# A four-layer graph network: segments' ends and message network as one program, and the sort's scatters spread anew

**Profiler page.** The page is one execution under the profiler, slowest core; times in us unless marked ns, Lnnn a source line. Parts: engine busy times, 40 slices in busy tenths (PEclk is TensorE's granted clock), DMA queues, the critical chain, the costliest instruction groups (busy, mean ns, idle before and its releaser), DMA issues. The chain is left out here.

```text
span 6278.6 us, 73473 instructions
## 1 busy us (share of the span) xinstructions
PE 2850.0 (45%) x17919; PEld 2269.6 (36%) x17920; DVE 3737.8 (60%) x6918; ACT 1705.9 (27%) x5068; POOL 3457.5 (55%) x3350
## 2 busy tenths in 40 slices
PE   5545678333333334467614434434431344443442
PEld 2334555233333333345413334334331333333332
DVE  6445434255556566354626777777672767767767
ACT  0345000011111111000003344354340335435434
POOL 4775455655556563445364666666515566566561
PEclk7656889566666666678855555555555555555555
DMA  5200920455556554400021111111111111111110
GB/s 108 51 1 0 270 72 1 128 156 170 166 162 179 163 174 139 149 4 1 9 46 44 39 42 38 39 42 38 34 20 43 40 38 39 41 38 39 41 31 13
DMA packets 481592, 446.76 MB, mean 71 GB/s; under 512 B 123994, under 2 KB 428445, under 8 KB 480940
## 3 DMA queue, kind: packets, MB, share of 16 engines
q1 hardware_dynamic: 226490, 202.24, 11.9%
q0 software_dynamic: 116768, 136.51, 9.3%
q10 hardware_dynamic: 138066, 104.78, 5.7%
HBM read 306.93 MB, written 136.34 MB: 71 GB/s over the span
## 5 line engine op out<-in xcount | busy, mean ns | idle before, releaser
L2448 POOL DMA_INDIRECT tg<-tab_d,tail_ids x1632 | 1711.3, 1049 | 1148.8 <-DVEq L2767 609.4
L1630 POOL DMA_INDIRECT xg<-tab_d,src_i x784 | 768.8, 981 | 520.6 <-DVEq L1755 265.0
L2473 PE MATMUL hr<-near_table,near_hot 128*128 x4896 | 662.1, 276 | 798.3 <-issue 409.9
L2481 PE MATMUL acc<-msg,sum_hot 128*96 128x65 f32 x3264 | 561.2, 364 | 978.1 <-ACT msg L2555 788.0
L2481 PEld LDWEIGHTS acc<-msg,sum_hot 128*96 128x96 f32 x3264 | 536.1, 277 | 1002.2 <-issue 1002.1
L2473 PEld LDWEIGHTS hr<-near_table,near_hot 128*128 128x128 f16 x4896 | 504.6, 106 | 954.9 <-issue 845.9
L2528 ACT ACTIVATE pr<-hr 128x396 f32<-128x396 f32 x576 | 274.4, 482 | 1233.0 <-remote 707.4
L474 POOL DMA_INDIRECT sorted_edges_d<-place_batch x294 | 298.7, 1016 | 296.7 <-DMA place_batch<-place_queue_d 119.2
L2542 ACT ACTIVATE msg<-tg,coef_b 128x64 f32<-128x64 f32 x1632 | 398.5, 335 | 2.6 <-DVEq L2962 2.6
L2549 ACT ACTIVATE pr<-pr,coef_c 128x64 f32<-128x64 f32 x1496 | 374.9, 336 | 46.6 <-issue 43.3
L474 POOL DMA_INDIRECT sorted_edges_d<-held_beside_hops x252 | 242.2, 961 | 262.6 <-PE hopps L1053 114.8
(11 more groups left out here) (509 smaller groups left out, 5773.6 us busy)
## 6 DMA issues: line engine op xcount, KB each, us to landing
spread_d<-zeros ACTq DMA_DIRECT2D x56, 896.0 KB
ex<-spread_d SPq DMA_DIRECT2D x112, 448.0 KB
msg_d<-back ACTq DMA_DIRECT2D x112, 448.0 KB
near_hot<-head_row_d SPq DMA_DIRECT2D x96, 408.0 KB
tg<-tab_d,tail_ids POOLq DMA_INDIRECT x1632
idsU<-dst_short_d SPq DMA_DIRECT2D x112, 224.0 KB
pairs_d<-pair_m SPq DMA_DIRECT2D x3, 4800.0 KB
pair_m<-pairs_d SPq DMA_DIRECT2D x3, 4800.0 KB
```

What stands on the lines that cost most here:

```text
L1630: l.eng.indirect_dma_start(xg[j.c % ROWS][:, half * H + k, :], None, K.tab1, bass.IndirectOffsetOnAxis(ap=src_i[:, t:t + 1], axis=0)).then ...
L2448: e.indirect_dma_start(tg[:, u % TAILS * GQ + k, :], None, K.tab3, bass.IndirectOffsetOnAxis(ap=K.tail_ids[:, u * GQ + k:u * GQ + k + 1], ...
L2473: ins = e.matmul(hr[(u * FILLS + g) % 2][:, c:c + PW3], near_hot[u % HOTS][:, k, :], rows[:, bass.ds(at[k] + n * PW3, PW3)], start=n == 0, ...
L2481: ins = e.matmul(sums[:, bass.ds(at[k], D + 1)], sum_hot[u % 2][:, k, :], msg[u % QN][:, k, :], start=False, stop=False, skip_group_check= ...
```

**Timings so far.**

- median of 3 runs: 6270.3 us (6262.68 to 6273.63)
- the profiled execution's own time: 6280.49 us
- its span (first to last instruction): 6278.6 us
- busy: VectorE, GpSimd, TensorE, ScalarE: 60%, 55%, 45%, 27%
- mean granted TensorE clock: 0.624
- "ends" and "message" in the trace: 2519.2 to 2608.9 us
- building the pair matrix in the trace: about 213 to 640 us

**Computes.**

```python
x = _layernorm(x + _L0_gnn_ref(x, edge_index, 4), axis=-1)
x = _layernorm(x + _L1_gnn_ref(x, src, dst, ...), axis=-1)
x = _layernorm(x + _L2_gnn_ref(x, edge_index, ...), axis=-1)
x = _layernorm(x + _L3_gnn_ref(x, relation_emb, edge_index, edge_type_33), axis=-1)
```

```python
m_sum = jax.ops.segment_sum(m, end, num_segments=n)
m_max = jax.ops.segment_max(m, end, num_segments=n)
m_max = jnp.where(jnp.isneginf(m_max), jnp.float32(0.0), m_max)
node_inputs = jnp.concatenate([m_max, m_sum, x], axis=1)
h2 = jax.nn.relu(node_inputs @ Wn1 + bn1)
x_out = h2 @ Wn2 + bn2 + x
```

**Change tried.** "ends" and "message" become one program. TensorE turns a span of blocks as soon as the group with its last block is merged (`merged`). VectorE merges groups 0 to 4 and takes the network's spans 0, 1 and 2 behind groups 2, 3 and 4. GpSimd's gathers are followed by its 14 scatters, and all four parts of the pair matrix are loaded from the start of the program. The sort's batches are spread anew: 14 beside the building (before 17), 18 beside the hops, 1 beside the message network, and 5, 6 and 5 (before 4, 5 and 4) beside the three products; there, a scatter waits for work two steps further back than before (`ahead=2`).

```diff
-HELD = (3, 35)
-HELD_BUILD = 17
+HELD = (3, 32)
+HELD_BUILD = 14
 ...
-def place_batches(l, K, first, count, pace=None, stored=BATCH, held=None):
+def place_batches(l, K, first, count, pace=None, stored=BATCH, held=None, ahead=0):
 ...
-            if pace is not None and done and done % stored == 0:
-                l.eng.wait_ge(pace, done // stored)
+            if pace is not None and done % stored == 0 and done // stored > ahead:
+                l.eng.wait_ge(pace, done // stored - ahead)
                 l.eng.sem_inc(l.sink, 1)
 ...
-                place_batches(l, self.K, *batches, full[0], (BATCH * batches[1] + NB // 2) // (NB // 2 + 1))
+                place_batches(l, self.K, *batches, full[0], (BATCH * batches[1] + NB // 2) // (NB // 2 + 1), ahead=2)
 ...
-                place_batches(l, self.K, 20, 18, full[0], 5, (held, held_in))
+                place_batches(l, self.K, 17, 18, full[0], 5, (held, held_in))
 ...
-def gather_ends(nc, K, rows, base, deg, out, other, mid, loads, pairs, dinv, t):
...
-            pairs.load(l, 0, LOADS // 2)
...
-        drive(nc, "ends", dict(vector=vector, gpsimd=gpsimd, sync=sync))
 ...
             def turn(n):
                 b, c = spans[n]
+                e.wait_ge(merged, (b + c - 1) // FEW + 1)
+                e.sem_inc(l.sink, 1)
 ...
+            def merge(n):
+                now = slice(n * FEW, (n + 1) * FEW)
+                v.wait_ge(got[n], 16 * FEW)
+                v.tensor_tensor(out[:, now, 0:D], out[:, now, 0:D], other[:, now, 0:D], ALU.max).then_inc(l.sem, l.add(1))
+                v.tensor_tensor(out[:, now, D:2 * D], out[:, now, D:2 * D], other[:, now, D:2 * D], ALU.add).then_inc(l.sem, l.add(1))
+                v.wait_ge(l.sem, l.done())
+                v.tensor_tensor(out[:, now, :], out[:, now, :], wide(K.has[:, now], 2 * D), ALU.mult).then_inc(merged, 1)
 ...
+            for n in range(5):
+                merge(n)
+                if n >= 2:
+                    take(n - 2)
+            for n in range(3, len(spans)):
+                take(n)
 ...
         def gpsimd(l):
-            place_batches(l, K, 38, 1)
+            e = l.eng
+            e.wait_ge(placed, 1)
+            e.sem_inc(l.sink, 1)
+            for n in range(NB):
+                e.indirect_dma_start(mm[:, n, :], None, rows, bass.IndirectOffsetOnAxis(ap=endi[:, n:n + 1], axis=0)).then_inc(got[n // FEW], 16)
+            place_batches(l, K, 35, 1)
 
         def sync(l):
-            queue_batches(l, K, 38, 1)
-            pairs.load(l, LOADS // 2, LOADS)
+            e = l.eng
+            e.dma_start(mid, row_of(rows[EH - 1, :])).then_inc(middle, 16)
+            for w, i in loads:
+                e.dma_start(w, i).then_inc(loaded, 16)
+            queue_batches(l, K, 35, 1)
+            pairs.load(l, 0, LOADS)
 ...
-        conv(x, B2[:, :, R], B1[:, :, L], narrow, (39, 4), beside_first)
+        conv(x, B2[:, :, R], B1[:, :, L], narrow, (36, 5), beside_first)
 ...
-        conv(B1, B2, B2, broad, (45, 5), beside_second)
+        conv(B1, B2, B2, broad, (43, 6), beside_second)
 ...
-            A.product(scaled(B2[:, :, L], B2[:, :, R]), apart, B2[:, :, R], narrow, gathered, (52, 4), unrolled=True)
+            A.product(scaled(B2[:, :, L], B2[:, :, R]), apart, B2[:, :, R], narrow, gathered, (51, 5), unrolled=True)
```

More of the change, by code:

```diff
@@ L1142, in sync @@
                 cells = self.K.pairs[0:NP * PW, 0].rearrange("(b p j) -> p b j", p=P, j=PW)
-                l.eng.dma_start(held[:, :, :, :], self.K.queue[20:38, :, :, :].rearrange("n p two k -> p n two k")).then_inc(held_in, 16)
+                l.eng.dma_start(held[:, :, :, :], self.K.queue[17:35, :, :, :].rearrange("n p two k -> p n two k")).then_inc(held_in, 16)
                 for c0, c1 in self.columns:
@@ L1487 @@
 FEW = NB // 5
-def gather_ends(nc, K, rows, base, deg, out, other, mid, loads, pairs, dinv, t):
[L1493 to L1537, removed]
-            pairs.load(l, 0, LOADS // 2)
-            e.wait_ge(loaded, 16 * len(loads))
-            for n in range(5):
-                e.wait_ge(got[n], 16 * FEW)
-        drive(nc, "ends", dict(vector=vector, gpsimd=gpsimd, sync=sync))
@@ L1818, in finish1 @@
     o, x = B1[:, :, 0:D], K.x[:, :, :]
-    gather_ends(nc, K, K.msg, K.dst_base[:, :], K.deg[:, :], mm, h2, mid,
-                [(wn1a, W["Wn1"][0:P, :]), (wn1b, W["Wn1"][P:3 * D, :]), (wn2, W["Wn2"]),
-                 (bn1, W["bn1"].unsqueeze(1)), (bn2, row_of(W["bn2"]))] + loads, pairs, dinv, t)
+    rows, base, deg = K.msg, K.dst_base[:, :], K.deg[:, :]
+    loads = [(wn1a, W["Wn1"][0:P, :]), (wn1b, W["Wn1"][P:3 * D, :]), (wn2, W["Wn2"]),
+             (bn1, W["bn1"].unsqueeze(1)), (bn2, row_of(W["bn2"]))] + loads
     turned_mm, turned_x, hidden = ([spare[0:parts, at + (2 * j + s) * 512:at + (2 * j + s + 1) * 512] for s in range(2)]
@@ L1825, in finish1 @@
     with Scope(nc) as st:
+        sb = lambda n, s, d: st.enter_context(nc.sbuf_tensor(fresh(n), s, d))
         sem = lambda n: st.sem(fresh(n))
@@ L1828, in finish1 @@
         tmm, tx, hp, op = (ps(n, P) for n in ("turned_mm", "turned_x", "hidden_sums", "out_sums"))
-        flipped, copied, hidden_summed, hidden_made, summed, taken = (
-            sem(n) for n in ("flipped", "copied", "hidden_summed", "hidden_made", "out_summed", "out_taken"))
+        end, endi = sb("end", [P, NB], F32), sb("endi", [P, NB], I32)
+        flipped, copied, hidden_summed, hidden_made, summed, taken, placed, middle, loaded, merged = (
+            sem(n) for n in ("flipped", "copied", "hidden_summed", "hidden_made", "out_summed", "out_taken", "ends_placed", "middle_in", "ends_in", "ends_merged"))
+        got = [st.gather_sem(fresh(f"got_ends{n}")) for n in range(5)]
         def tensor(l):
@@ L1863, in tensor @@
                     turn(n + 1)
+                if n == 0:
+                    e.wait_ge(loaded, 16 * len(loads))
+                    e.sem_inc(l.sink, 1)
                 hide(n)
@@ L1882, in scalar @@
             copy(0)
+            a.wait_ge(loaded, 16 * len(loads))
             for n in range(len(spans)):
@@ L1889, in vector, with take @@
             v = l.eng
-            for n, (b, c) in enumerate(spans):
+            out, other = mm, h2
+            v.tensor_tensor(end[:, :], base, deg, ALU.add).then_inc(l.sem, l.add(1))
+            v.tensor_scalar(K.cross[:, :], base, float(EH), None, ALU.is_lt).then_inc(l.sem, l.add(1))
+            v.wait_ge(l.sem, l.done())
+            v.tensor_scalar(endi[:, :], end[:, :], -1.0, 0.0, ALU.add, ALU.max).then_inc(placed, 1)
+            v.scalar_tensor_tensor(K.cross[:, :], end[:, :], float(EH), K.cross[:, :], ALU.is_gt, ALU.mult).then_inc(l.sem, l.add(1))
+            v.tensor_scalar(K.has[:, :], deg, 0.0, None, ALU.is_gt).then_inc(l.sem, l.add(1))
+            v.tensor_scalar(K.col_a[:, 0:NB], deg, 1.0, None, ALU.add).then_inc(l.sem, l.add(1))
+            inverse_root(l, dinv, K.col_a[:, 0:NB], t)
+            v.tensor_scalar(K.col_a[:, 0:NB], K.cross[:, :], -1.0, BIG, ALU.add, ALU.mult).then_inc(l.sem, l.add(1))
+            v.wait_ge(middle, 16)
+            v.tensor_tensor(other, mid.unsqueeze(1).to_broadcast([P, NB, 2 * D]), wide(K.cross[:, :], 2 * D), ALU.mult).then_inc(l.sem, l.add(1))
+            v.wait_ge(l.sem, l.done())
+            v.tensor_tensor(other[:, :, 0:D], other[:, :, 0:D], wide(K.col_a[:, 0:NB]), ALU.add).then_inc(l.sem, l.add(1))
+            v.wait_ge(l.sem, l.done())
+            def merge(n):
[3 more added lines that the diff above has]
+                v.tensor_tensor(out[:, now, D:2 * D], out[:, now, D:2 * D], other[:, now, D:2 * D], ALU.add).then_inc(l.sem, l.add(1))
+                v.wait_ge(l.sem, l.done())
+                v.tensor_tensor(out[:, now, :], out[:, now, :], wide(K.has[:, now], 2 * D), ALU.mult).then_inc(merged, 1)
+            def take(n):
+                b, c = spans[n]
                 now = slice(b, b + c)
                 v.wait_ge(summed, n + 1)
+                if n == 0:
+                    v.wait_ge(loaded, 16 * len(loads))
                 v.tensor_tensor(o[:, now, :], op[n % 2][:, 0:c * D].rearrange("p (c k) -> p c k", k=D), bn2.unsqueeze(1).to_broadcast([P, c, D]), ALU.add).then_inc(l.sem, l.add(1))
@@ L1903, in gpsimd @@
         def gpsimd(l):
-            place_batches(l, K, 38, 1)
-        def sync(l):
-            queue_batches(l, K, 38, 1)
-            pairs.load(l, LOADS // 2, LOADS)
+            e = l.eng
+            e.wait_ge(placed, 1)
+            e.sem_inc(l.sink, 1)
+            for n in range(NB):
+                e.indirect_dma_start(mm[:, n, :], None, rows, bass.IndirectOffsetOnAxis(ap=endi[:, n:n + 1], axis=0)).then_inc(got[n // FEW], 16)
+            place_batches(l, K, 35, 1)
+        def sync(l):
+            e = l.eng
[4 more added lines that the diff above has]
+            pairs.load(l, 0, LOADS)
+            e.wait_ge(loaded, 16 * len(loads))
+            for n in range(5):
+                e.wait_ge(got[n], 16 * FEW)
```

(6 more changed lines are left out.)

**Forecast.** The prediction took a serial chain of merges, takes and TensorE spans, not the pair matrix's load, to set the time where the change acts; 10 + 4 + 5 - 3 = 16 us gained gave 6254 us, 6236 to 6271 in 8 of 10 cases.

**Outcome.** Change in run time: +0.36%.

The change makes the kernel slower: 6282.2 us against 6261.9 us (medians of 42 runs each; the 6270.3 us given above are from the first three), a ratio of 1.0036 with the 95% interval 1.0020 to 1.0053, that is 13 to 33 us. The profiled execution of the changed kernel spans 6299.0 us, that of before 6278.6 us.

A forecast was written before the change was run, and what follows sets the result against it.

The forecast's parts named there:

- 10 us of overlap: Message network: restart, first fill and about three takes hidden under the gathers, 20 us, less later last merge and span: 10 net.
- The building of the pair matrix: 5 us forecast: Pair-matrix building: its scatters end some 50 us earlier, at a rate perhaps 10% better without them: 5 us gained.

**Why the prediction was wrong.**

It forecast 6254 us, 16 us less than the 6270.3 us then known, in 6236 to 6271 us; the kernel measured 6282.2 us, 20 us slower than before by the medians of 42 runs each.

**The step that failed: one more scatter per pair of columns fits, so 42 more cost the third layer's products perhaps 3 us.** They cost 34 us, and 60 us with the looser pace; this is the main cause of the outcome. The step took GpSimd's pause of 1.9 us per pair of columns for free room. But the other engines catch up in that pause: VectorE's emptying of a finished bank waits, mostly, for the end of a run of indirect DMAs, beside five of them in the kernel before up to 3 us, and beside the unbroken runs of 20 and 24 in the first products 9 to 17 us after the column's end, where it is at most 0.8 us without them. TensorE then stands for the bank or does its matmuls one by one with gaps of 1.4 to 2.5 us inside a column, and runs at full rate again when GpSimd pauses. So the pause does not shrink by a scatter put in; the round of a column pair grows, from 8.0 us to 9.4 us with six scatters where the columns alone need 7.4 us.

In the changed kernel's first product GpSimd issued 24 scatters in one run of 31 us, and TensorE stood or crawled from the 19th of these microseconds until 3 us after the run. In the traces the three products grew from 348.6 to 408.9 us, by 60 us, of which at most 14 us are the same matmuls at a lower granted clock (0.79 to 0.83 after, 0.87 to 0.91 before). With the changed counts but the strict pace of before they took 382.5 us, so 34 of the 60 us are the 42 more scatters and 26 us the looser pace on top of them; without any scatter beside them they took 317.4 us. Putting reads from DRAM in place of the scatters left them at 410.9 us, so the scattered writes are not the cause; what both share is GpSimd's issuing of indirect DMAs and the small transfers that follow, and no run separates these two. The trace before showed the same stall where twelve scatters followed each other in the second product: the bank was emptied 8.7 us after the column's end, 2.2 us after the run.

**The looser pace was passed over.** The prediction named the counts and gave the pace no price. With the counts of before and the looser pace alone the products took 358.3 us, 10 us more than in the trace before, and the kernel 1.0035 (1.0002 to 1.0069) of its time.

**The merged program: 14 us forecast.** The overlap did not pay beside the scatters, and what it gives by itself is not shown. It was priced at 10 us of overlap and 4 us of a VectorE idle of 9 us being hidden. In the traces the stretch from the first load of the segments' ends to the first product matmul took 94 and 91 us as two programs, and 88, 98, 91, 96 and 99 us merged (mean 94): nothing gained. The VectorE idle of 9 us, of which the prediction said that the sums were almost there, was very likely the same stall: the sums had been there for 8 us, and it ended 2.2 us after the last of the 14 scatters, as did one of 7 us in the other trace with two programs. In all five merged kernels with the 14 scatters VectorE stood once for 16 to 27 us, until 1.8 to 3.8 us after the run of scatters. With the program merged, these 14 scatters moved beside the building of the pair matrix, and the counts and pace of before in the products, the stretch took 77 us and the kernel 0.9961 (0.9929 to 0.9993) of the time of before. No run moved the scatters without merging, so the 17 us between 94 and 77 are not divided. If without the scatters the two programs had only been spared their idle of 9 us, some 8 us would be left for the merging, an estimate.

**The building of the pair matrix: 5 us forecast, neither shown nor refuted.** Between 240 and 560 us of the trace before, with scatters, VectorE did 102 instructions, 12.8 in 40 us; after the change, between 520 and 600 us and without them, 37, that is 18.5 in 40 us. The 42 scatters at 1.26 us are 53 us; at these two rates that gives some 16 us back, an estimate. The prediction had used one window beside the end of the stage, which is why it saw 10%. But the mean of 12.8 hides two states: with scatters VectorE did 16 to 19 instructions in some windows of 40 us and 2 in the worst, where GpSimd issued 31 scatters without a pause. The building itself took 373 to 426 us in three traces with 17 batches (mean 401) and 374 to 422 us in four with 14 (mean 397), so how often it stalls counts for more than the three batches.

**What stays open.** Products +60 us, building -16 us by estimate, the merged stretch about 0: that is +44 us, where 13 to 33 us were measured; with the 4 us by which the mean buildings differ, it would be +56 us. From the start to the first load of the segments' ends the four traces with 14 batches beside the building took 2480.9 us in the mean, three with 17 batches 2504.5 us, which would close the sum, but the groups spread over 46 and 27 us, and a part of the difference lies in the first layer's hops and the second layer's edge loop, where no instruction of the kernel was changed but for which batches are placed. No experiment took this apart.

**The way to the other side.** The prediction gave slower by over 0.2% a chance of 0.09, with 6285 us, by idles of the 9 us kind coming three times and the products slowing with their scatters. The idle came once, of 17 us, in a stretch that took no longer for it than before, and the products slowed by 60 us; 0.09 was too little for a change that fills an engine which the rows already showed beside slowed neighbours.

**What to carry to other kernels.**

An engine with idle time is not therefore free: before work is added to it, compare the rate of its neighbours in windows with and without it, over the whole stage and not in one window. Here background indirect DMAs were cheap at five or six to a round with a pause behind them (0.17 us each), and dear when one more made the group and its pause outlast the work beside it (0.8 us each) or when they came without a pause (1.4 us each, both together). So they belong in small groups, beside stages with slack, and away from short chains that pass from engine to engine. An idle that recurs in each round may be caused by the very work that one wants to add to. When a merge of two programs gains nothing, look at what runs beside the chain before doubting the overlap: moving 14 scatters turned the merged program from no measurable gain into 25 us by the medians (4 to 44 by the interval).

**What the runs showed of the hardware that was not expected.**

An unbroken run of indirect DMAs from GpSimd, one per 1.26 us, slows or stops other engines, and they go on at full rate when it ends. In the third layer's first product, beside runs of 24 scatters, 20 scatters, 24 reads and 6 scatters, VectorE sat idle for 10.7, 12.9, 18.4 and 5.9 us, of which its work had been ready for 8.8, 10.3, 16.7 and 3.0 us; in the last three it went on 1.0, 1.8 and 1.5 us after the end of the run, in the first once within it. TensorE crawled inside a column at one matmul per 2 to 3 us, where it does 52 in 7.6 us without the run. In the message network ScalarE went on 0.7 us after a run of 14 in the changed kernel, and VectorE 1.8 us after it in the one with the merged program alone. It takes some time to set in: in the first product after the change TensorE still did 53 matmuls in 6.1 us after 12 us of scatters. In the products the DMA queues carried 0 to 4 GB/s when VectorE and TensorE stood, so it is not bandwidth. In the message network even the load of the pair matrix fell, to 184 GB/s in a window beside the scatters, against 376 GB/s in the same window without them. Reads of 128 single numbers do it as writes do. A run by itself does not always do it. In the message network the 25 gathers of whole rows before the scatters come unbroken too, one per 1.25 us. In the last 7 us of them ScalarE and VectorE began within 0.1 us of the work they waited for in the kernel without the 14 scatters, while in the one with the merged program alone ScalarE was 2.1 us late. Why, stays open. The profile hides it: it puts the idle time down to "issue" or to a DMA that had long landed.

By what path it works no run here shows. The Trainium skill, "DMA: Bandwidth & Descriptors", section "SWDGE vs HWDGE vs iDMA", says that GpSimd writes the descriptors of such DMAs into rings that lie in the on-chip memory, and names VectorE as able to lock it out there. It names no effect on TensorE or ScalarE; no run here shows the rings, and what was measured here is the reverse, engines held up while GpSimd issues, and the page says nothing of that.
